# Moving the first chunk's preparation into stage one of an attention kernel with top-k selection

### What is the reference?

```python
xn = layernorm(x)
q, k, v = proj(wq, bq), proj(wk, bk), proj(wv, bv)          # [4, 16, 2048, 16]
idx_scores = relu(einsum('bse,bae->bsa', xn @ wqi.T + bqi, xn[:, :A] @ wki.T + bki))
_, top_idx = top_k(idx_scores, 64)
scores = concat(q . k[top_idx], q . k[:, A:]) * 0.25        # the window part is causal by its mask
weights = softmax(scores)
out = (weights over v[top_idx] and v[:, A:]) @ wo.T + bo
g = einsum('btmh,mh->btm', relu((xn @ Win + bin_)[..., None] * W1 + b1), W2) + b2
return x + out + g @ Wout + bout
```

### What does the change do?

The buffers for keys and values live for the whole kernel, and stage one's `hidden`, `x_in`, `rest` and `w_nat` lie in the half of the keys' buffer whose heads come last (`FIRST_HEAD` puts heads 8 to 15 first). The sixteen window maxima of chunk 0, their turn and split, and the loads of the shift rows are done in slots of stage one; so are the ones rows and the loads of keys and values of the first two quads, which the sync queue issues at the start of stage-one chunks 6 to 9. Selections are counted half a tile (8 steps) later in stage two, so stage one does 4 tiles and 8 operations (76) of them where it did 85; pairs of index scores move from steps 5 and 11 of a tile to 11 and 15, masks from 6 and 13 to 10 and 13. In a step TensorE weighs the values of the step before directly after the scores, ahead of the job and the pair. The helpers for windows, turn, split and loads move into the shared class with the same bodies.

```diff
+FIRST_HEAD = (8, 12, 0, 4)
...
-PAIR_STEPS = (5, 11)
+PAIR_STEPS = (11, 15)
 def misc_jobs():
@@ -82,7 +86,7 @@
     at[7], at[9] = ("turn", 0), ("turn", 1)
     at[12], at[14] = ("proj", 0), ("proj", 1)
     for t in range(TILES):
-        for i, r in enumerate((6, 13)):
+        for i, r in enumerate((10, 13)):
...
-INDEX_LEAD, TOPK_LEAD, MASK_LEAD = 6, 5, 4
+INDEX_LEAD, TOPK_LEAD, TOPK_AHEAD, MASK_LEAD = 6, 4, 8, 4
...
-SELECT_JOBS = INDEX_LEAD * INDEX_PIECES + MASK_LEAD * 2
+def early_slots():
+    at = {1 + 4 * g + i: ("index", g, i) for g in range(2) for i in range(INDEX_PIECES)}
+    for g in range(MASK_LEAD):
+        first = FIRST_OP + OPS * (g + 1) + 6
+        for i in range(2):
+            at[first + i] = ("mask", g, i)
+        for i in range(INDEX_PIECES):
+            at[first + 2 + i] = ("index", g + 2, i)
+        for i in range(QUADS):
+            at[first - 10 + 3 * i] = ("window", g, i)
+    at[max(at) + 1] = ("shift", 0, 0)
+    return at
+FIRST_OP = 5
+OPS = 2 * (TOPK // 8) + 1
+EARLY_SLOTS = early_slots()
+EARLY_ORDER = [EARLY_SLOTS[n] for n in sorted(EARLY_SLOTS)]
+assert len(EARLY_ORDER) == PRO_JOBS
 def pro_job(kind, g, i=0):
-    if kind == "index":
-        return 4 * g + i if g < 2 else 8 + 6 * (g - 2) + 2 + i
-    if kind == "mask":
-        return 8 + 6 * g + i
-    return SELECT_JOBS + (4 * g + i if kind == "window" else TILES * QUADS)
+    return EARLY_ORDER.index((kind, g, i))
...
-class Selection:
-    def __init__(self, nc, ctx, index_qk, ident_b):
+class Shared:
...
+        self.v_sb = sb("v_sb", [P, QUADS, 4, KEY_TILES * V_COLS])
+        self.keys = sb("keys", [P, HEADS, SEQ], bf16)
...
+    def ones_rows(self, q):
+        heads = slice(FIRST_HEAD[q], FIRST_HEAD[q] + 4)
+        self.nc.gpsimd.memset(self.keys[STACK:ROWS, heads].rearrange("p h t -> p (h t)").bitcast(mybir.dt.float32), BF16_ONES)\
+            .then_inc(self.ones_ready, 1)
+    def load_keys(self, queue, k_parts, b, q, loaded):
+        heads = slice(FIRST_HEAD[q], FIRST_HEAD[q] + 4)
+        for dst, src in stacked(self.keys[:, heads], k_parts, 1, heads, bass.ds(b * SEQ, SEQ)):
+            queue.dma_start(dst, src).then_inc(loaded, 16)
+    def load_values(self, queue, b, q, loaded):
+        for j, to, n, at, first, tiles in VALUE_LOADS:
+            src = (to + j * BLOCK) % P if first < ASSOC_TILES else to
+            queue.dma_start(self.v_sb[to:to + n, q, j, at * V_COLS:(at + tiles) * V_COLS],
+                            self.values[bass.ds(b, 1), FIRST_HEAD[q] + j, src:src + n, first * V_COLS:(first + tiles) * V_COLS]
+                            .rearrange("b p c -> (b p) c")).then_inc(loaded, 16)
+    def load_shift(self, sp, queries, loaded):
+        for j in range(SHIFT_ROWS):
+            for t in range(TILES):
+                sp.dma_start(queries[STACK + j:STACK + j + 1, :, t * P:(t + 1) * P],
+                             self.shift_parts[t * HEADS:(t + 1) * HEADS, j]).then_inc(loaded, 16)
...
-        w_nat = sb("w_nat", [P, 4, CC, DIM])
...
-        x_in = sb("x_in", [P, 2, TILES, DIM])
...
-        hidden = sb("hidden", [P, PAIRS_J, CHUNK])
+        spare = select.keys[:, 0:HEADS // 2].rearrange("p h t -> p (h t)").bitcast(f32)
+        hidden = spare[:, 0:PAIRS_J * CHUNK].rearrange("p (j s) -> p j s", j=PAIRS_J)
+        x_in = spare[:, 8 * CHUNK:12 * CHUNK].rearrange("p (u t d) -> p u t d", u=2, t=TILES)
+        rest = spare[:, 12 * CHUNK:16 * CHUNK].rearrange("p (i c s) -> p i c s", i=2, c=CC)
+        w_nat = hidden[:, 0:4].rearrange("p i (c d) -> p i c d", c=CC)
...
                 if k == BESIDE:
                     sp.wait_ge(i_stored, 16 * (BESIDE + 1))
-                    sp.wait_ge(parts_stored, 64 * (BESIDE + 1))
-                    select.load_queries(sp, q_parts, select.first_queries, select.q_loaded, 0)
                     for g in range(2):
                         select.load_index_q(sp, g, g)
+                if k == BESIDE + 1:
+                    sp.wait_ge(parts_stored, 64 * (BESIDE + 1))
+                    sp.wait_ge(v_stored, 16 * (BESIDE + 1))
+                    select.load_queries(sp, q_parts, select.first_queries, select.q_loaded, 0)
+                if k == CHUNKS - 1:
+                    sp.wait_ge(select.shift_split, 1)
+                    select.load_shift(sp, select.first_queries, select.first_shift_loaded)
+                if BESIDE + 2 <= k < BESIDE + 6:
+                    q, part = divmod(k - BESIDE - 2, 2)
+                    if part == 0:
+                        select.load_keys(sp, k_parts, 0, q, select.early_loaded[q])
+                    else:
+                        select.load_values(sp, 0, q, select.early_loaded[q])
...
+            pool.wait_ge(ident_ready, 3)
+            for q in range(QUADS // 2):
+                pool.wait_ge(select.ones_ready, q) if q > 0 else None
+                select.ones_rows(q)
+            pool.wait_ge(select.ones_ready, QUADS // 2)
...
+            def drain_early(k, point):
+                job = EARLY_SLOTS.get(slot(k, point))
+                if job and job[0] == "window":
+                    select.drain_window(dve, pro_job(*job), *job[1:])
+                elif job and job[0] == "shift":
+                    count = pro_job(*job)
+                    dve.wait_ge(select.misc_filled, count + 1)
+                    select.split_shift(dve, select.split_step, 0, select.misc_drained, count, select.shift_split)
             def beside(k, point):
-                if 0 <= slot(k, point) - 4 < TOPK_LEAD * OPS:
-                    g, r = divmod(slot(k, point) - 4, OPS)
+                if 1 <= point <= 6:
+                    drain_early(k, point - 1)
+                if 0 <= slot(k, point) - FIRST_OP < TOPK_LEAD * OPS + TOPK_AHEAD:
+                    g, r = divmod(slot(k, point) - FIRST_OP, OPS)
...
+                    elif kind == "window":
+                        if (g, i) == (0, 0):
+                            pe.wait_ge(select.window_loaded, 16 * len(PAIRS))
+                            pe.wait_ge(select.q_loaded, 16 * len(PAIRS))
+                        select.fill_window(pe, pro_job(kind, g, i), select.first_queries, g, i)
                     else:
-                        select.fill_mask(pe, pro_job(kind, g, i), g, i)
+                        pe.wait_ge(select.misc_drained, pro_job(kind, g, i))
+                        select.turn_maxima(select.misc_filled)
...
-            sp.wait_ge(shift_split, 1)
-            load_shift(0, shift_loaded[0])
...
-            for q in range(QUADS):
-                nc.gpsimd.memset(keys[STACK:ROWS, 4 * q:4 * q + 4].rearrange("p h t -> p (h t)").bitcast(f32),
-                                 BF16_ONES).then_inc(ones_ready, 1)
-                load_quad(0, q)
+            for q in range(QUADS // 2, QUADS):
+                pool.wait_ge(ones_ready, q)
+                select.ones_rows(q)
+                select.load_keys(pool, k_parts, 0, q, keys_loaded[q])
+                select.load_values(pool, 0, q, keys_loaded[q])
...
-            for t in range(TILES):
-                for q in range(QUADS):
-                    drain_window(pro_job("window", t, q), t, q)
-            dve.wait_ge(misc_filled, pro_job("shift", 0) + 1)
-            split_shift(split_step, 0, misc_drained, pro_job("shift", 0), shift_split)
...
+                        t, r = divmod(s + TOPK_AHEAD, WINDOW_STEPS)
                         tile, p = TILES * n + t + TOPK_LEAD, (t + TOPK_LEAD) % 2
                         if tile >= TOKENS // P:
                             continue
-                        if t > 0:
-                            scored_by = exps_done, SCORE_BUFS + pair_turn(n, t - 1, 1) + 1
+                        if t >= 2:
+                            scored_by = exps_done, SCORE_BUFS + pair_turn(n, t - 2, 1) + 1
                         elif n > 0:
-                            scored_by = exps_done, SCORE_BUFS + pair_turn(n - 1, TILES - 1, 1) + 1
+                            scored_by = exps_done, SCORE_BUFS + pair_turn(n - 1, t + 2, 1) + 1
                         else:
-                            scored_by = misc_drained, SELECT_JOBS
+                            scored_by = misc_drained, pro_job("index", INDEX_LEAD - 1, 3) + 1
                         select.topk_op(dve, tile, p, r, scored_by)
                         if r == WINDOW_STEPS - 1:
-                            dve.wait_ge(misc_filled, jobs_before(n) + job_position(n, "mask", (t, 1)) + 1)
+                            if t > 0:
+                                dve.wait_ge(misc_filled, jobs_before(n) + job_position(n, "mask", (t - 1, 1)) + 1)
+                            elif n > 0:
+                                dve.wait_ge(misc_filled, jobs_before(n - 1) + job_position(n - 1, "mask", (TILES - 1, 1)) + 1)
+                            else:
+                                dve.wait_ge(misc_filled, pro_job("mask", MASK_LEAD - 1, 1) + 1)
                             select.topk_op(dve, tile, p, r + 1)
...
```

(95 more changed lines are left out.)

45 lines of the change are left out of this document (22 added, 23 removed).

### Where does the old version spend its time?

How to read it: one execution, slowest core, us unless ns; L and a number is a source line. 1 busy time by engine, 2 the same in 40 slices (tenths; PEclk the granted TensorE clock), 3 DMA queues, 4 the chain that set the end, 5 groups by cost and what they waited for, 6 DMA issues and landing times.

```text
span 3330.0 us, 74008 instructions
## 1 busy us (share of the span) xinstructions
PE 3146.4 (94%) x32826; PEld 1030.5 (31%) x32826; DVE 2701.1 (81%) x2541; ACT 2451.8 (74%) x2735; POOL 343.2 (10%) x491
## 2 busy tenths in 40 slices
PE   6788876999999999999999999999999999999998
PEld 3344431232322323232323232323232232323222
DVE  3399875989898988989898989898989898998400
ACT  4455535878778787878787878787877878787876
POOL 2333343000000220000001210000002200000000
PEclk9899987999999999999999999999999999999999
DMA  4544457020202450201104430202024502020000
GB/s 119 134 126 126 125 128 96 3 35 3 28 21 28 61 74 15 29 9 19 25 14 55 61 54 7 32 3 35 14 28 61 80 9 29 9 28 9 9 14 8
DMA packets 158244, 147.10 MB, mean 44 GB/s; under 512 B 53331, under 2 KB 147542, under 8 KB 157910
## 3 DMA queue, kind: packets, MB, share of 16 engines
q1 hardware_dynamic: 139766, 104.24, 15.0%
q0 software_dynamic: 16256, 37.64, 8.3%
q10 hardware_dynamic: 1888, 0.28, 0.1%
HBM read 86.26 MB, written 55.05 MB: 42 GB/s over the span
## 4 chain that ended last, share of the span: by engine, by line
PE 65%; ACT 10%; DVE 7%; issue 3%; DMA 0%; SPq 0%; DVEq 0%
PE outs L1185 23%; PE scores L1243 23%; PE scores L1146 9%; ACT probs L990 7%; PE scores L1135 4%; ACT masks L247 2%; PE misc L1117 2%; PE misc L1174 2%; DVE index_scores L260 2%; DVE top L258 2%; DVE maxima L1008 2%; DVE left_out L264 1%; PE misc L1160 1%; PE misc L1166 1%; PE misc L231 1%
## 5 line engine op out<-in xcount | busy, mean ns | idle before, releaser
L990 ACT ACTIVATE probs<-scores 128x1024 f32<-128x1024 f32 x2048 | 1981.7, 1022 | 597.0 <-PE scores L1146 568.7
L258 DVE MAX8 top<-index_scores 128x8 f32<-128x1920 f32 x512 | 1104.1, 2156 | 10.1 <-issue 0.9
L1185 PE MATMUL outs<-probs,v_sb 128*17 128x512 f32 x8192 | 1081.3, 599 | 20.7 <-ACT probs L990 12.5
L260 DVE MATCH_REPLACE8 index_scores<-top,index_scores 128x1920 f32<-128x1920 f32 x512 | 1097.0, 2143 | 0.0
L1243 PE MATMUL scores<-queries,keys 99*128 99x512 bf16 x3840 | 1002.6, 383 | 25.8 <-DMA queries<-shift_parts 21.3
L1243 PEld LDWEIGHTS scores<-queries,keys 99*128 99x128 bf16 x3840 | 297.3, 98 | 1065.1 <-ACT probs L990 449.8
L1146 PE MATMUL scores<-masks,exclude_diag 32*32 32x512 bf16 x15360 | 419.9, 385 | 6.5 <-issue 6.5
L1146 PEld LDWEIGHTS scores<-masks,exclude_diag 32*32 32x32 bf16 x15360 | 132.4, 87 | 416.8 <-issue 416.7
L1008 DVE TENSOR_REDUCE maxima<-misc 128x4 f32<-128x512 f32 x256 | 174.5, 682 | 71.9 <-PE misc L1117 71.9
L1185 PEld LDWEIGHTS outs<-probs,v_sb 128*17 128x17 f32 x8192 | 136.7, 95 | 283.6 <-issue 150.9
L1027 DVE RECIPROCAL inverse<-misc 128x16 f32<-128x16 f32 x64 | 15.9, 248 | 214.2 <-PE misc L1160 214.2
(11 more groups left out here) (109 smaller groups left out, 1701.3 us busy)
## 6 DMA issues: line engine op xcount, KB each, us to landing
queries<-q_parts SPq DMA_DIRECT2D x96, 256.0 KB, 9.6
keys<-k_parts POOLq DMA_DIRECT2D x96, 256.0 KB, 11.3
q_parts<-parts SPq DMA_DIRECT2D x32, 384.0 KB, 2.7
k_parts<-parts SPq DMA_DIRECT2D x32, 384.0 KB, 2.7
x_in<-in_L_attn_x_dram SPq DMA_DIRECT2D x18, 512.0 KB, 3.8
values<-v_out SPq DMA_DIRECT2D x16, 544.0 KB, 5.8
residual<-res SPq DMA_DIRECT2D x16, 512.0 KB, 3.0
y<-residual SPq DMA_DIRECT2D x16, 512.0 KB, 3.9
```

The source lines that it names most:

```text
L258: self.nc.vector.max(self.top8[:, :], self.index_scores[p][:, :]).then_inc(self.topk_step, 1)
L260: self.nc.vector.match_replace(self.index_scores[p][:, :], self.top8[:, :], self.index_scores[p][:, :], -1.0)\
L990: nc.scalar.activation(probs[s % 2][:, 2 * h:2 * h + 2], scores[:, buf * 2 * CHUNK:(buf + 1) * 2 * CHUNK] .rearrange("p (a s) -> p a s", a ...
L1185: mm = nc.tensor.matmul(outs[32 * j:32 * j + V_COLS, :], v_sb[:, q, j, kt * V_COLS:(kt + 1) * V_COLS], probs[s % 2][:, j], start=kt == 0, ...
```

### How fast was the old version?

| what | value |
|---|---|
| median of three runs (lowest to highest) | 3337.27 us (3335.37 to 3337.88) |
| the profiled execution: its time, its span | 3332.28 us, 3330.0 us |
| busy, share of the span: TensorE, VectorE, ScalarE, GpSimd | 94%, 81%, 74%, 10% |
| ScalarE idle ahead of its first exponential at 525.78 us | 45.33 us |
| granted TensorE clock, 515 to 555 us | 0.76 |
| one stage-two step with a window job, start to start of its scores | 2.64 us |
| one MAX8, one MATCH_REPLACE8 of 128x1920 | 2156 ns, 2143 ns |

### What did the forecast say?

It took stage two as bound by TensorE and the time between the stages by one serial chain. 3337 - 44 + 5 = 3298 us, less about 3 us for the run-up, gave 3295 us, range 3277 to 3320.

### Did it help?

| | before | after |
|---|---|---|
| median of four runs (lowest to highest) | 3337.57 us (3335.37 to 3338.37) | 3283.52 us (3279.28 to 3286.52) |
| the profiled execution: its time, its span | 3332.28 us, 3330.0 us | 3286.52 us, 3284.3 us |

What follows compares the result with a forecast made beforehand.

Steps and rivals of the forecast that it cites:

- The chain between the stages: Between stages one and two: serial chain from first window matmul to first scores matmul, 44.3 us; moving it takes off 44 us.
- Stage one pays 5 us: In stage one: VectorE's work even or slightly better, but 38 more DMA issues and 16 more TensorE handoffs add 5 us.
- The new loads in stage one delay it: In stage one: 38 more DMA issues on the sync queue, some 0.5 us each, can delay stores and fills; within 5 us.
- The order inside a step moves work without removing any: In stage two: the new order moves TensorE work without removing any; 2.5 us of idle in 200 leave little; nothing added.
- The shorter slack of masks and selections: In stage two: left_out three steps ahead of its mask, formerly seven, is enough; if too short, 1 us at 60 tiles, 3355 us.
- A faster run-up of 3 us: After the shorter pause between the stages: the run-up should lose less at the reduced clock, about 3 us.

### Why was the prediction right in its total and wrong in two of its terms?

The kernel went from 3337.6 to 3283.5 us. The prediction said 3295 us, in a range from 3277 to 3320, by four terms: 44 us off for the chain between the stages, 5 us back for stage one, nothing for stage two, and 3 us off for a shorter run-up. That the total came out near is luck. The move of the chain, from which it expected 39 us, earned nothing in sum: 43.0 us less from the flag (the last thing stage one writes) to the first scores, and 44.0 us more in chunks 5 to 15 of stage one. The gain came from two places where it had put nothing: stage two was 33.0 us shorter, and chunk 4 of stage one 17.5 us. The main cause of the gain is the order inside a step of stage two, with the weighing of the values directly behind the scores: with that alone put into the kernel before, the time fell from 3337.6 to 3307.4 us, 30 of the 54 us.

- **The chain between the stages is gone: right.** The sixteen window maxima, their turn and split and the shift loads lay on the path, one behind the other, with ScalarE idle. The time from the flag to the first scores fell from 47.9 to 4.9 us, 43.0 us of the 44 forecast. This is the largest single saving, and the next point took all of it back. It needed both halves of the change: with the loads of the first two quads' keys and values (a quad is four heads) put behind stage one on the sync queue, and the shift rows still ready early, the handoff took 46.6 us in the one execution measured, TensorE waiting for values. In the kernel before, where GpSimd's queue loaded the first quad with less beside it, that quad had landed 27.7 us behind the flag; an estimate from that trace is that the loads left there would have cost some 28 us.
- **Stage one pays 5 us: wrong, chunks 5 to 15 paid 44.0.** The prediction weighed VectorE's busy time, 13 us of maxima added and 20 us of selections taken away, and that held: VectorE was busy for 266.8 us in these chunks where it had been for 271.7. It named the sixteen handoffs as a delay too, but gave them and the new DMA issues 5 us together, worked out from no row. What it left out is who stands while a job passes between the engines. All jobs go through one PSUM bank, and VectorE empties it at a later place in its program than the one at which TensorE fills it; at the next job TensorE waits, and its own stage-one work, which VectorE needs in turn, stands behind that wait. The trace shows 48.7 us of TensorE waiting for the maxima in nine waits, none before. Other waits became shorter, so TensorE was idle for 30.4 us more; it was also busy for 13.6 us more, 6.4 of them the jobs' own matmuls and the rest together with a granted clock of 0.93 where it had been 0.97. Without the sixteen jobs these chunks took 290.4 us, 53.3 less than with them and 9.3 less than before; with each maximum taken one slot earlier in VectorE's program they took 324.4, and the whole kernel 3260.1 us. The Trainium skill, page "PSUM — Partial Sum Buffer", section "Engine vs sequencer instructions", says that VectorE's queue is strictly first in, first out and that TensorE's matmuls start in program order. The trace agrees: at 340.57 us the maximum comes behind all VectorE work ahead of it, and TensorE runs no matmul for 3.72 us until its fill at 341.31 us, behind the maximum.
- **The new loads in stage one delay it: wrong as a reason.** The 5 us were put down in part to 38 more issues on the sync queue. With those taken out of stage one, its chunks 5 to 15 took 343.5 us instead of 343.7.
- **A long chunk was overlooked.** Chunk 4 of stage one fell from 55.3 to 37.8 us. In the kernel before, TensorE had waited 19.7 us in it for the loads of the index vectors, issued behind six query loads; the change puts these a chunk later. With the query loads put ahead again, chunk 4 took 49.5 us (one execution), so their order makes at least 11.7 of the 17.5 us. The prediction had no term for it, though the diff moves those loads and the trace of before holds the wait.
- **The order inside a step moves work without removing any: wrong, stage two lost 33.0 us.** The prediction took TensorE's busy share of 197.5 in 200 us as a floor. It was none: the busy time itself depended on which group of matmuls follows which. With only the order changed in the kernel before, stage two took 2775.4 us instead of 2806.7, TensorE's busy time in it fell by 31.4 us for the same 31,410 matmuls, and the kernel took 3307.4 us. A window step took 2.55 us instead of 2.65. The Trainium skill, "Perfetto Trace Analysis", section "Identifying the Most-Contended Engine", warns that occupancy by matmuls is not a good measure of the distance to the limit, because pipelined instructions look smaller in the trace. The trace agrees with the warning: 98% busy (2749.09 of 2806.70 us) left 31.4 us to gain.
- **The shorter slack of masks and selections: harmless, as forecast.** No stall appeared; with the order undone and the steps kept, stage two took 2783.4 us, 23 us less than before. The moved steps therefore help by themselves. Together with the order they give 33 us, where the order alone gives 31. In a usual chunk a pair of index matmuls added 1.00 us to an ordinary step. In the last step of a quad it added 0.84 (2.11 to 2.95 us) in two of the four, 1.00 in the third and 0.15 in the one that ends the chunk (3.94 to 4.09), 1.2 us less for the four pairs. So the moved pairs account for more than half of the 1.7 us by which the moved steps alone shortened a usual chunk; they were not tried alone.
- **A faster run-up of 3 us: mis-sized, 0.4 us.** The first chunk of stage two was 0.1 us under the usual chunk before (174.6 and 174.7 us) and 0.5 under it after (171.1 and 171.6), though the granted clock around its start was 0.87 (502 to 542 us) where it had been 0.76 (515 to 555 us). The first chunk has no output jobs of a chunk before it, so only the difference between the two kernels counts.

In one line: the time fell by 43 us at the handoff, 33 in stage two and 18 in chunk 4, and rose by 44 in the other chunks of stage one. What stays open is the 5.8 us of chunk 4 that the order of loads doesn't explain, and the pauses of TensorE in stage two for which the profile names no releaser: 8.5 us before, 15.6 after, and 6.1 without the window jobs of stage one, where stage two was 12 us shorter. The 3.8 us ahead of chunk 4 are in part scatter: in five more traces, of the changed kernel with one edit each that leaves this part as it is or nearly so, chunk 4 began at 120.3 to 122.1 us, where it had begun at 120.3 before and at 124.1 after.

### What carries over to other kernels?

When a serial chain is moved beside other work, cost the handoffs and not only the busy time; here they took back all that the move had gained. Ask, for each job that passes from one in-order engine to another, at which place of the second engine's program it is drained, and what the first one has to do next. A busy share near 100% on TensorE need not be a floor for its time while the order of its groups can still change: here 98% was none. List every wait in the touched stage of the trace before, the short and the early ones too: a moved load can pay where nobody looks.

### What did the runs show of the hardware?

In these runs the cost of a job on TensorE depended on its neighbours. Four bf16 window matmuls between bf16 exclusions and f32 value matmuls took 0.33 us from start to start; between the f32 value matmuls and the bf16 scores they took 0.23 us, with the weight loads of the scores starting 0.18 us after the first window matmul, all at a granted clock of 1.00. Transposes and projections in f32 gained likewise from that place (a norm step 2.90 to 2.80 us, a projection step 4.35 to 4.15). Not every job gained: with the order alone changed, a step with the first eight transposes of a mask went from 2.87 to 2.77 us, and one with the other seven from 2.70 to 2.80. Which property of the neighbours decides it, their type, their shape or their weight loads, was not tried.
